# The feed-forward gate of a four-batch block: copies, one Silu and one product per batch in place of a Tanh and two products per block

## The chip, the core and the metric

One core of a Trainium2 chip runs the whole program. The metric is device time in microseconds (us): the time from start to end of one execution. The engines are TensorE (PE in the profile, its weight loads PEld), VectorE (DVE), ScalarE (ACT), GpSimd (POOL) and SyncE (SP). Each runs its own instructions strictly in order, and semaphores join them.

## What is computed

The inputs are `x` (4 batches, 256 rows, 256 columns) and a context (4, 256, 128). The reference adds four terms to `x` in turn, each times `tanh` of a gain. Cut to what matters here:

```
x = x + tanh(g_xattn[0]) * attention(layernorm(x), ctx)          # x1 in the kernel
x = x + tanh(g_ffn[0])   * ffn(layernorm(x))                     # x2
x = x + tanh(g_xattn[1]) * state_space_scan(ctx, layernorm(x))   # y, gated by silu(z)
x = x + tanh(g_ffn[1])   * product_key_experts(layernorm(x))

def ffn(x):                       # 256 -> 704 -> 256
    g = (x @ gate_w.T) * gate_s
    u = (x @ up_w.T) * up_s
    return ((silu(g) * u) @ down_w.T) * down_s
```

The change touches `silu(g) * u` alone. The scan is over 256 steps, 256 channels and 16 states, and depends on the context, not on `x`.

## The kernel before

After a front stage (projections, softplus, the first attention) comes a stage in which four things run side by side: the state-space scan, and, for each batch of 256 rows, the attention of the next batch, the feed-forward of this one, and small layernorm work. After it comes the experts' stage, which the change doesn't touch.

The scan is cut into 64 units, `g` from 0 to 63, of 128 channels by 512 steps (two batches) and one state. It is 16 units (`UNITS`) to each batch `b` of the other work; `now = g - 16*b` is the place within a batch, and "unit 8" below means `now` = 8. For each unit ScalarE computes `exp(delta * A)` into one of three PSUM banks (`decay`, L574), and VectorE scans over it (`scan`, L841). Units of even states are scanned into SBUF (`hk`) and multiplied by C on GpSimd, both units of a state in one operation (L399); those of odd states are scanned in PSUM and multiplied by C on VectorE (`times_c`, L853). GpSimd also makes `dBu` (L392). TensorE adds each product to `y` in PSUM by a transposing matmul (`add_y`, `add_kept`, L1169). `decay(g)` waits until unit g-3 has left its bank: the scan for an even state, the product for an odd one.

The feed-forward of a batch has six blocks of 128 hidden channels (the last of 64). `gate_up(b, i)` on TensorE writes gate and up values of block `i` side by side into PSUM bank 6 or 7 by turns (L1193), so that block `i` may start once the banks of block `i-2` were read. ScalarE's `gate` computes Tanh of half the scaled gate value (L584); VectorE's `hidden` makes `hdn` of it in two steps (L859, L862), since silu(z) = z/2 * (1 + tanh(z/2)). `down_x2` (L1202) multiplies all six blocks by the down weights, and VectorE adds the result to `x` (`x2`, L868).

The order on each engine is written by hand. On ScalarE and VectorE the loop over `g` places side work by tables: `GATES[b][i]` is the unit at which block i's `gate` and `hidden` stand, `MAXES` and the offsets to it place the next batch's row maximum, exponentials (`softmax_exp`, unit 5 in batches 1 and 2), `copy_xlT`; `SHARES` and its offsets place `normalise` (L454, unit 8) and `copy_attT` (L476, unit 9); `X1_AT` places `x1` (L742), `X2_AT` places `x2`. `copy_zT` (L561) stands at unit 12. In batch 0 most of these stand one or two units later. TensorE's order is in the loop over `b`.

## Time and profile before

| | |
|---|---|
| median of 3 runs | 383.44 us (381.09 to 385.42) |
| the profiled execution | 381.97 us, span of its instructions 380.2 us |
| VectorE busy | 300.2 us, 79% of the span |
| TensorE busy | 317.6 us, 84% |
| ScalarE busy | 147.0 us, 39% |
| GpSimd busy | 141.9 us, 37% |
| the stage with the scan | 46.65 us to about 187 us of the span |

Busy time is summed over the whole span. The 1.8 us between the span and the execution's time lie around the instructions. GpSimd is busy in the scan's stage and nearly idle in the experts' stage.

### The profile page before, as it was taken

What the parts mean: (1) busy time and instruction counts of PE and PEld (TensorE: products, weight loads), DVE (VectorE), ACT (ScalarE), POOL (GpSimd) and SP (SyncE); (2) the same over time, 40 slices, a digit from 0 to 9 for tenths busy, and PEclk for the clock granted to TensorE, in tenths of its full rate; (3) what the DMA queues carried; (4) which work ended last, traced back from release to release, by engine and by line L of the source; (5) the groups of instructions that cost most, each with busy time, mean ns of one, the idle gap of its engine ahead of it and who ended that gap; (6) DMA issues with size and microseconds to landing.
All of it is one profiled execution on the core that took longest, in us unless ns stands there. A gap on an engine that the chain in (4) does not pass through costs nothing.

```text
span 380.2 us, 6288 instructions
## 1 busy us (share of the span) xinstructions
PE 317.6 (84%) x2216; PEld 258.7 (68%) x2216; DVE 300.2 (79%) x767; ACT 147.0 (39%) x269; POOL 141.9 (37%) x114
## 2 busy tenths in 40 slices
PE   5866369979997997698547979789959999999797
...
GB/s 218 232 172 2 2 192 98 123 208 99 231 231 112 145 209 235 113 84 55 0 2 1 0 43 2 43 1 48 24 43 2 30 39 41 0 0 70 43 2 28
DMA packets 21097, 30.62 MB, mean 81 GB/s; under 512 B 3096, under 2 KB 11376, under 8 KB 20816
## 3 DMA queue, kind: packets, MB, share of 16 engines
...
q14 instruction: 11, 0.09, 0.1%
...
## 4 chain that ended last, share of the span: by engine, by line
PE 29%; DVE 14%; issue 2%; DMA 2%; SPq 2%; ACT 1%; POOL 1%; DVEq 0%; ACTq 0%; POOLq 0%
PE ps L1314 11%; PE ps L1294 7%; PE ps L1306 6%; PE ps L1281 3%; PE ps L1267 2%; DVE sb_arena L1025 2%; DMA sb_arena<-sb_arena 2%; SPq L330 2%; DVE sb_arena L927 1%; DVE sb_top L939 1%; DVE sb_topi L944 1%; DVE sb_arena L1033 1%; DVE sb_eq L987 1%; DVE sb_eq L982 1%; DVE sb_picked L991 1%
## 5 line engine op out<-in xcount | busy, mean ns | idle before, releaser
L392 POOL TENSOR_TENSOR sb_arena<-sb_du,sb_arena 128x1024 f32<-128x1024 f32 x31 | 73.7, 2391 | 3.1 <-DVE ps L841 1.6
L1314 PE MATMUL ps<-sb_e_up,sb_arena 128*128 128x256 f32 x256 | 57.1, 382 | 1.3 <-DVE sb_arena L927 1.3
L1294 PE MATMUL ps<-sb_arena,sb_e_down 128*128 128x256 f32 x256 | 56.0, 379 | 0.7 <-ACT sb_du L650 0.7
L1314 PEld LDWEIGHTS ps<-sb_e_up,sb_arena 128*128 128x128 f32 x256 | 48.1, 190 | 8.3 <-DVE sb_arena L927 1.5
L1294 PEld LDWEIGHTS ps<-sb_arena,sb_e_down 128*128 128x128 f32 x256 | 48.6, 190 | 7.4 <-ACT sb_du L650 0.9
L574 ACT ACTIVATE ps<-sb_delta,sb_A 128x512 f32<-128x512 f32 x64 | 43.6, 688 | 20.0 <-DVE sb_arena L853 11.7
L399 POOL TENSOR_TENSOR sb_arena<-sb_arena 128x1024 f32<-128x1024 f32 x16 | 37.7, 2359 | 17.0 <-DVE sb_arena L841 16.7
L841 DVE TENSOR_TENSOR_SCAN sb_arena<-ps,sb_arena 128x512 f32<-128x512 f32 x32 | 38.2, 1210 | 4.7 <-ACT ps L574 4.7
L927 DVE TENSOR_TENSOR sb_arena<-sb_arena,ps 128x2048 f32<-128x2048 f32 x8 | 18.3, 2287 | 29.7 <-PE ps L1306 29.7
L841 DVE TENSOR_TENSOR_SCAN ps<-ps,sb_arena 128x512 f32<-128x512 f32 x32 | 38.9, 1217 | 2.9 <-ACT ps L574 2.9
L656 ACT ACTIVATE sb_arena<-ps 128x512 f32<-128x512 f32 x32 | 19.1, 597 | 54.9 <-PE ps L1294 54.9
L1193 PE MATMUL ps<-sb_x2T,sb_gate_w 128*128 128x256 f32 (+1 forms) x96 | 30.1, 443 | 8.5 <-DVE sb_hdn L862 4.6
L1169 PE MATMUL ps<-sb_ident,sb_arena 128*128 128x128 f32 x256 | 32.4, 275 | 4.5 <-DVE sb_arena L853 4.5
L1306 PE MATMUL ps<-sb_arena 128*128 128x64 bf16 x768 | 26.5, 200 | 11.1 <-DMA sb_arena<-sb_arena 8.5
L1169 PEld LDWEIGHTS ps<-sb_ident,sb_arena 128*128 128x128 f32 x256 | 28.3, 140 | 9.0 <-DVE sb_arena L853 6.2
L1306 PEld LDWEIGHTS ps<-sb_arena 128*128 128x128 bf16 x768 | 25.9, 103 | 12.5 <-issue 7.5
L1193 PEld LDWEIGHTS ps<-sb_x2T,sb_gate_w 128*128 128x128 f32 (+1 forms) x96 | 19.0, 211 | 14.9 <-DVE sb_hdn L862 5.8
L1193 PE MATMUL ps<-sb_x2T,sb_up_w 128*128 128x256 f32 (+1 forms) x96 | 28.3, 423 | 0.0
L650 ACT COPY sb_du<-ps 128x512 f32<-128x512 f32 x16 | 8.6, 589 | 44.2 <-PE ps L1267 44.2
L1202 PE MATMUL ps<-sb_down_w,sb_hdn 128*128 128x256 f32 (+1 forms) x96 | 23.8, 393 | 0.9 <-DVE sb_hdn L862 0.9
L1193 PEld LDWEIGHTS ps<-sb_x2T,sb_up_w 128*128 128x128 f32 (+1 forms) x96 | 20.3, 212 | 4.6
L853 DVE TENSOR_TENSOR sb_arena<-ps,sb_arena 128x512 f32<-128x512 f32 x32 | 22.0, 686 | 1.6
...
## 6 DMA issues: line engine op xcount, KB each, us to landing
...
```

Of the source, the lines that this page charges most:

```text
L392: pool.tensor_tensor(dBu[:, slot], du[:, :, half * HT:half * HT + HT], bbc[:, slot, :].unsqueeze(1).to_broadcast([P, NC, HT]), ALU.mult).t ...
L399: pool.tensor_tensor(mine, mine, cbc[:, slot, :].unsqueeze(1).to_broadcast([P, NC, HT]), ALU.mult)\
L574: act.activation(h_ps[:, g % BANKS, :], delta[:, c, half * HT:half * HT + HT], ACT.Exp, scale=A[:, c * DS + state:c * DS + state + 1]).the ...
L841: dve.tensor_tensor_scan(h, h_ps[:, g % BANKS, :], dBu[:, g // NC % STATES, g % NC, :], 0.0, ALU.mult, ALU.add).then_inc(scanned, 1)
L853: dve.tensor_tensor(hc[:, n % SLOTS, :], h_ps[:, g % BANKS, :], cbc[:, state % STATES, :], ALU.mult)\
L927: dve.tensor_tensor(mine, mine, W_ps.rearrange("p j g r -> p r g j"), ALU.mult)\
L1169: last = pe.matmul(yT_ps[:, t // TB, t % TB, c * P:c * P + P], src[:, t * P:t * P + P], ident[:, :], is_transpose=True, start=False, stop= ...
L1193: last = pe.matmul(ps[0:m, 6 + s, n * S:n * S + S], w[:, k, i * P:i * P + m], x2T[:, k, :], start=(k == 0), stop=(k == DK_F - 1))
L1202: last = pe.matmul(down_ps_v[:, t, :], hdn[0:m, i, t * P:t * P + P], down_w[0:m, i, :], start=(i == 0), stop=(i == NI - 1))
L1294: last = pe.matmul(ps[:, 5 + n % 2, r * S:r * S + S], e_down[:, k, row * NK:row * NK + NK], xnT[:, k, :], start=(k == 0), stop=(k == DK_F ...
L1306: last = pe.matmul(W_ps[:, j], Y[:, s, j, :], XW[:, s, q, :, j], start=(q == 0), stop=(q == PARTS - 1))
L1314: last = pe.matmul(out_ps[s], GT[:, r, s * P:s * P + P], e_up[:, r, :], start=(r == 0), stop=(r == ROWS - 1))
```

## The change

Every block is now copied from PSUM by ScalarE: the gate half times `gate_s` into `hdn`, the up half times `up_s` into a new tensor `ups`. Both copies are `Copy` activations with a scale per partition. When the six blocks of a batch are there, ScalarE applies one Silu over 128x1536 elements of `hdn` in place (`feed`), and VectorE multiplies it by `ups` in one operation (`hidden`, at unit `FEEDS[b]`). Blocks 4 and 5 stand one unit earlier in every batch. TensorE waits for the copies in place of `hdn_ready`, and computes blocks 4 and 5 ahead of the additions to `y` of units 2, 3, 6 and of the kept states.

```diff
-GATES = ((3, 4, 5, 6, 8, 9), (1, 2, 4, 5, 7, 8), (1, 2, 4, 5, 7, 8), (1, 2, 4, 5, 7, 8))
+GATES = ((3, 4, 5, 6, 7, 8), (1, 2, 4, 5, 6, 7), (1, 2, 4, 5, 6, 7), (1, 2, 4, 5, 6, 7))
+FEEDS = (10, 9, 9, 9)
...
-        th = sb("th", [P, 2, S])
-        ga = sb("ga", [P, 2, S])
+        ups = sb("ups", [P, NI, S])
...
+            pool.memset(hdn[:, NI - 1, :], 0.0).then_inc(tail_ready, 1)
+            pool.memset(ups[:, NI - 1, :], 0.0).then_inc(tail_ready, 1)
...
                 act.wait_ge(gu_ps, b * NI + i + 1)
-                if i >= 2:
-
-                    act.wait_ge(hdn_ready, b * NI + i - 1)
-                act.activation(th[0:m, s, :], ps[0:m, 6 + s, 0:S], ACT.Tanh, scale=half_gs[0:m, i:i + 1])\
-                    .then_inc(gate_act, 1)
+                act.activation(hdn[0:m, i, :], ps[0:m, 6 + s, 0:S], ACT.Copy, scale=gate_s[0:m, i:i + 1])\
+                    .then_inc(gate_copied, 1)
+                act.activation(ups[0:m, i, :], ps[0:m, 6 + s, S:2 * S], ACT.Copy, scale=up_s[0:m, i:i + 1])\
+                    .then_inc(gate_copied, 1)
+
+            def feed(b):
+
+                act.wait_ge(gate_copied, (b + 1) * 2 * NI)
+                act.activation(hdn[:, :, :], hdn[:, :, :], ACT.Silu).then_inc(gate_act, 1)
...
+                    if now == GATES[b][NI - 1]:
+                        feed(b)
...
-            dve.tensor_scalar(half_gs[:, :], gate_s[:, :], 0.5, None, ALU.mult).then_inc(front_step, front.one())
-            dve.wait_ge(front_step, front.now())
-            dve.tensor_tensor(both_s[:, :], half_gs[:, :], up_s[:, :], ALU.mult).then_inc(front_step, front.one())
...
-            def hidden(b, i):
-                m, s = chunk(i), i % 2
-                dve.wait_ge(gate_act, b * NI + i + 1)
-                dve.scalar_tensor_tensor(ga[0:m, s, :], th[0:m, s, :], 1.0, ps[0:m, 6 + s, 0:S], ALU.add, ALU.mult)\
-                   .then_inc(ga_scaled, 1)
-                dve.wait_ge(ga_scaled, b * NI + i + 1)
-                dve.scalar_tensor_tensor(hdn[0:m, i, :], ps[0:m, 6 + s, S:2 * S], both_s[0:m, i:i + 1], ga[0:m, s, :],
-                                         ALU.mult, ALU.mult).then_inc(hdn_ready, 1)
+            def hidden(b):
+                dve.wait_ge(gate_act, b + 1)
+                dve.tensor_tensor(hdn[:, :, :], hdn[:, :, :], ups[:, :, :], ALU.mult).then_inc(hdn_ready, 1)
...
-                    for i in range(NI):
-                        if now == GATES[b][i]:
-                            hidden(b, i)
+                    if now == FEEDS[b]:
+                        hidden(b)
...
-                    pe.wait_ge(hdn_ready, b * NI + i - 1)
+                    pe.wait_ge(gate_copied, (b * NI + i - 1) * 2)
...
-                pe.wait_ge(hdn_ready, b * NI + NI)
+                pe.wait_ge(hdn_ready, b + 1)
...
                 gate_up(b, 3)
+                gate_up(b, 4)
+                if more:
+                    turn_xl(b + 1)
+                gate_up(b, 5)
                 add_y(b, 2)
                 add_kept(b, 0)
                 add_y(b, 3)
-                if more:
-                    turn_xl(b + 1)
-                gate_up(b, 4)
-                gate_up(b, 5)
```

ScalarE's instructions in batch 1, from the copy of the turned layernorm (`copy_xlT`) to that of the turned attention (`copy_attT`). Before:

```order
L461 COPY sb_xlT<-ps 128x512
L574 ACTIVATE ps<-sb_delta,sb_A 128x512
L584 ACTIVATE sb_th<-ps,sb_half_gs 128x256
L574 ACTIVATE ps<-sb_delta,sb_A 128x512
L601 DMA sb_e_down<-e_downT 128x2x2048
L584 ACTIVATE sb_th<-ps,sb_half_gs 64x256
L454 ACTIVATE sb_att<-sb_att,sb_row_inv 128x256 x2
L574 ACTIVATE ps<-sb_delta,sb_A 128x512
L476 COPY sb_attT<-ps 128x512
```

The same place after the change:

```order
L464 COPY sb_xlT<-ps 128x512
L578 ACTIVATE ps<-sb_delta,sb_A 128x512
L585 ACTIVATE sb_hdn<-ps,sb_gate_s 64x256
L587 ACTIVATE sb_ups<-ps,sb_up_s 64x256
L593 ACT_TABLE_LOAD
L593 ACTIVATE sb_hdn<-sb_hdn 128x1536
L578 ACT_TABLE_LOAD
L578 ACTIVATE ps<-sb_delta,sb_A 128x512
L609 DMA sb_e_down<-e_downT 128x2x2048
L457 ACTIVATE sb_att<-sb_att,sb_row_inv 128x256 x2
L578 ACTIVATE ps<-sb_delta,sb_A 128x512
L479 COPY sb_attT<-ps 128x512
```

The three `decay` rows (L574, now L578) are those of units 7, 8 and 9. Between the first and the second of them stood one Tanh; now there stand two copies, the Silu, and a table load on either side of it.

VectorE's instructions in batch 1 from the scan of unit 7 to the statistics after `x1`, with what each waits for. Before:

```order
L841 SCALAR_TENSOR_TENSOR ps<-ps,sb_arena 128x512 [waits dbu_ready,da_ready]
L859 SCALAR_TENSOR_TENSOR sb_ga<-sb_th,ps 128x256 [waits gate_act]
L862 SCALAR_TENSOR_TENSOR sb_hdn<-ps,sb_both_s,sb_ga 128x256 [waits ga_scaled]
L853 TENSOR_TENSOR sb_arena<-ps,sb_arena 128x512 [waits y_added,scanned,c_loaded3]
L841 SCALAR_TENSOR_TENSOR sb_arena<-ps,sb_arena 128x512 [waits y_kept,dbu_ready,da_ready]
L859 SCALAR_TENSOR_TENSOR sb_ga<-sb_th,ps 64x256 [waits gate_act]
L862 SCALAR_TENSOR_TENSOR sb_hdn<-ps,sb_both_s,sb_ga 64x256 [waits ga_scaled]
L841 SCALAR_TENSOR_TENSOR sb_arena<-ps,sb_arena 128x512 [waits y_kept,dbu_ready,da_ready]
L742 SCALAR_TENSOR_TENSOR sb_x<-ps,sb_gains,sb_x 128x512 [waits xm_ps]
L695 BN_STATS sb_stats<-sb_x 128x6 [waits x1_ready]
```

The same place after the change:

```order
L848 SCALAR_TENSOR_TENSOR ps<-ps,sb_arena 128x512 [waits dbu_ready,da_ready]
L860 TENSOR_TENSOR sb_arena<-ps,sb_arena 128x512 [waits y_added,scanned,c_loaded3]
L848 SCALAR_TENSOR_TENSOR sb_arena<-ps,sb_arena 128x512 [waits y_kept,dbu_ready,da_ready] x2
L865 TENSOR_TENSOR sb_hdn<-sb_hdn,sb_ups 128x1536 [waits gate_act]
L752 SCALAR_TENSOR_TENSOR sb_x<-ps,sb_gains,sb_x 128x512 [waits xm_ps]
L705 BN_STATS sb_stats<-sb_x 128x6 [waits x1_ready]
```

The two products of each block are gone from among the scans, and one product of 128x1536, both inputs in SBUF, stands behind the scan of unit 9 and ahead of `x1`.

## Rows read from the trace of the kernel before

**Rows 1.** Busy time, batches 0 to 2, each from unit 0 to the next's

```profile
46.65:83.80 37.15, 31.36 (x150) 24.35 (x150) 34.39 (x62) 18.30 (x36) 33.90 (x22) 0.91 0.46 151
83.80:121.42 37.62, 34.16 (x178) 27.70 (x178) 32.17 (x50) 20.74 (x41) 30.98 (x23) 0.93 0.53 172
121.42:157.17 35.75, 32.81 (x196) 27.44 (x195) 32.25 (x49) 20.95 (x42) 30.66 (x21) 1.00 0.53 177
```

Columns: stretch, its length, then busy us (and instructions) of PE, PEld, DVE, ACT, POOL, the granted clock as a share of full speed, DMA share, GB/s.

**Rows 2.** Timeline of ScalarE in batch 1: start us, us, line [idle before <-releaser]

```profile
94.44 0.47 ACT L584 ACTIVATE sb_th<-ps,sb_half_gs 128x256 f32<-128x256 f32 x1 [0.67 <-PE ps L1193]
94.81 0.47 ACT L471 ACTIVATE sb_att<-ps,sb_neg_max 128x256 f32<-128x256 f32 x1
...
97.78 0.70 ACT L574 ACTIVATE ps<-sb_delta,sb_A 128x512 f32<-128x512 f32 x1
...
99.23 0.68 ACT L574 ACTIVATE ps<-sb_delta,sb_A 128x512 f32<-128x512 f32 x1
...
101.14 0.90 ACT L454 ACTIVATE sb_att<-sb_att,sb_row_inv 128x256 f32<-128x256 f32 x2
...
113.36 0.59 ACT L561 COPY sb_u<-ps 128x512 f32<-128x512 f32 x1 [6.34 <-PE ps L1074]
```

**Rows 3.** Timeline of VectorE in batch 1

```profile
89.83 1.23 DVE L841 TENSOR_TENSOR_SCAN ps<-ps,sb_arena 128x512 f32<-128x512 f32 x1 [2.87 <-ACT ps L574]
...
103.14 1.21 DVE L841 TENSOR_TENSOR_SCAN sb_arena<-ps,sb_arena 128x512 f32<-128x512 f32 x1
...
106.23 0.72 DVE L742 SCALAR_TENSOR_TENSOR sb_x<-ps,sb_gains,sb_x 128x512 f32<-128x512 f32 x1
...
108.15 1.20 DVE L841 TENSOR_TENSOR_SCAN ps<-ps,sb_arena 128x512 f32<-128x512 f32 x1
...
114.58 1.22 DVE L841 TENSOR_TENSOR_SCAN sb_arena<-ps,sb_arena 128x512 f32<-128x512 f32 x1 [1.39 <-ACT ps L574]
```

**Rows 4.** Timeline of ScalarE: a table load in the front stage, the Silu of z

```profile
20.41 0.19 ACT L528 ACTIVATE sb_gains<-sb_gains 128x4 f32<-128x4 f32 x1
20.62 1.28 ACT L501 ACT_TABLE_LOAD   x1
21.91 1.15 ACT L501 ACTIVATE sb_arena<-sb_du 128x512 f32<-128x512 f32 x2
...
183.30 1.48 ACT L633 ACTIVATE sb_u<-sb_u 128x1536 f32<-128x1536 f32 x1
```

**Rows 5.** Groups by line: count, busy us, mean ns of one, idle before

```profile
L392 POOL TENSOR_TENSOR sb_arena<-sb_du,sb_arena 128x1024 f32<-128x1024 f32 x31 | 73.7, 2391 | 3.1 <-DVE ps L841 1.6 <-DVE sb_du L784 1.5
...
L862 DVE SCALAR_TENSOR_TENSOR sb_hdn<-ps,sb_both_s,sb_ga 128x256 f32<-128x256 f32 x20 | 9.7, 484 | 0.7
...
L859 DVE SCALAR_TENSOR_TENSOR sb_ga<-sb_th,ps 128x256 f32<-128x256 f32 x20 | 8.0, 400 | 0.0
...
L793 DVE TENSOR_TENSOR sb_down_w<-sb_down_w,sb_dsg 128x1280 f32<-128x1280 f32 x1 | 1.5, 1491 | 0.0
```

**Rows 6.** Timeline of GpSimd and VectorE where the scan begins

```profile
43.29 0.69 DVE L825 TENSOR_TENSOR sb_arena<-sb_du,sb_arena 128x512 f32<-128x512 f32 x1
...
43.33 5.61 POOL L392 TENSOR_TENSOR sb_arena<-sb_du,sb_arena 128x1024 f32<-128x1024 f32 x2 [1.49 <-DVE sb_du L784]
43.90 2.83 DVE L825 TENSOR_TENSOR sb_arena<-sb_du,sb_arena 128x512 f32<-128x512 f32 x1
```

**Rows 7.** Timeline of TensorE: gate matmuls after an idle stretch, down matmuls of batch 1

```profile
55.53 2.07 PE L1193 MATMUL ps<-sb_x2T,sb_gate_w 128*128 128x256 f32 x4 [2.27 <-DVE sb_hdn L862]
...
58.85 1.03 PE L1193 MATMUL ps<-sb_x2T,sb_gate_w 128*128 128x256 f32 x4
...
105.50 5.93 PE L1202 MATMUL ps<-sb_down_w,sb_hdn 128*128 128x256 f32 x24
```

**Rows 8.** Timeline of ScalarE in batches 0 and 2

```profile
58.39 1.09 ACT L448 ACTIVATE sb_xl<-sb_x,sb_shift,sb_rstd 128x256 f32<-128x256 f32 x2 [5.34 <-POOL sb_shift L375]
...
130.98 0.47 ACT L584 ACTIVATE sb_th<-ps,sb_half_gs 128x256 f32<-128x256 f32 x1 [1.88 <-PE ps L1193]
```

**Rows 9.** Timeline of VectorE in batches 0 and 2: `x1` and the scan of unit 10

```profile
73.53 0.73 DVE L742 SCALAR_TENSOR_TENSOR sb_x<-ps,sb_gains,sb_x 128x512 f32<-128x512 f32 x1
...
143.42 1.20 DVE L841 TENSOR_TENSOR_SCAN ps<-ps,sb_arena 128x512 f32<-128x512 f32 x1
```

6 lines of the change are left out of this document (4 added, 2 removed).

## The prediction, made before the changed kernel was run

> **What bounds the kernel now.** I read the busy time of each stretch first. In batches 0 to 2, from unit 0 of one to unit 0 of the next, VectorE is busy 32 to 34 us of 36 to 38, TensorE 31 to 34, GpSimd 31 to 34, ScalarE only 18 to 21 [rows 1]. So VectorE, TensorE and GpSimd share the load almost evenly, and ScalarE has 17 us to spare in a batch. By that table alone the change looks good: it takes work off VectorE and puts it on ScalarE.
>
> The second view is the timelines, and there the reader is to see where VectorE's few idle stretches end. In batch 1 the scan of unit 2 starts after 2.87 us of idle time, that of unit 13 after 1.39 us, and both times the releaser is ScalarE's `decay` [rows 3]. ScalarE itself was waiting then: for layernorm data from GpSimd in batch 0 [rows 8], for TensorE 6.34 us ahead of `copy_zT` in batch 1 [rows 2]. ScalarE's 17 spare us are therefore waits inside an ordered queue. Every `decay` behind such a wait, or behind a long operation, is a scan that can't start. The question is not how much ScalarE has to do, but how long it lets VectorE go without a `decay`, and VectorE can be at most three units behind it, since there are three banks.
>
> **What comes off VectorE.** Each block has one operation of 400 ns and one of 484 [rows 5], 0.88 us; 24 blocks make 21.2 us, 5.3 per batch. The product that replaces them is 128x1536 from SBUF. The nearest row is a product of 128x1280, also SBUF only, of 1.491 us [rows 5]; scaled by 1536/1280 it is 1.79 at most, as part of that row is fixed, and I take 1.8. Four are 7.2 us. Net, VectorE has 14.0 us less to do, 3.5 per batch. The two tiny preparations (`half_gs`, `both_s`) and the two memsets on GpSimd lie in the front stage beside other work; I take them at nothing, and at 0.3 us if that cover fails.
>
> **What goes onto ScalarE.** A copy of 128x256 from PSUM should take what the Tanh of the same form takes: the next operation starts 0.37 us after it [rows 2]. Twelve copies instead of six Tanhs add 6 x 0.37 = 2.2 us per batch. The Silu over 128x1536 has its own row, 1.48 us (z's, the same shape) [rows 4]. The scan's exponential and Silu don't share a table, so a table load stands on each side of it, 1.28 us each [rows 4]. The block from load to load is 1.28 + 1.48 + 1.28 = 4.04 us, in which no `decay` can be given.
>
> In those rows the load starts 0.02 us after the activation ahead of it has ended, and the next activation 0.01 us after the load [rows 4]. The Trainium skill (ScalarE: Activation LUTs, What ACT_TABLE_LOAD costs) puts a switch at 1283 ns for the load and 1380 ns for a drain, 2.66 us together. The row agrees on the load and shows nothing of the drain; by the page's figure, as an estimate, the block would be 6.8 us. The same page advises grouping activations by table set, which speaks against this change.
>
> **Batch 1, walked through.** Block 3's gate matmuls end unhindered before, so ScalarE still begins its gate at 94.44 [rows 2]. `decay` of unit 7 started at 97.78 [rows 2]. Now one more copy of block 3 and both copies of block 4 lie ahead of it, 3 x 0.37 = 1.1: 98.9. Then `decay` 7 (0.6), the copies of block 5 (0.74) and their completion (0.1), the Silu block (4.04): `decay` of unit 8 starts at 104.4, where it was 99.23 [rows 2], and unit 8's scan can start at 105.1. It started at 103.14 [rows 3]: 2.0 us late, although VectorE has less to do. So VectorE's 3.5 us and 2.0 more have turned into waiting for `decay` 8.
>
> After it ScalarE has `normalise` (0.80 in steps, 0.90 in the row [rows 2]), then `decay` 9: unit 9's scan can start at 106.5 and end at 107.65. Only now comes the product, to 109.4, and behind it `x1`, which started at 106.23 [rows 3]. The product also holds back `down_x2` on TensorE, which began at 105.50 [rows 7], and TensorE has idled for 3 us or so before, since `normalise` came late. After an idle stretch of 2.27 us four gate matmuls took 2.07 us, later ones 1.03 [rows 7], so I count the turn and the mix of the attention 1.1 us longer (the mean granted clock of these stretches is 0.91 and 0.93 [rows 1], so parts of them run at the lower level, 1.2 GHz): `x1` and `down_x2` start at about 110.5. The down matmuls take 5.93 us [rows 7]; after them come two additions and the turn of z, then `copy_zT`, which stands ahead of `decay` 13. That chain was there before (`copy_zT` at 113.36, scan 13 at 114.58 after a stall [rows 2, 3]). It moves from 105.5 to 110.5: **5.0 us** for batch 1. VectorE's work from `x1` to unit 12 would be done 2 us earlier than that, so it doesn't set it.
>
> **Batch 2.** The same walk from gate 3 at 130.98 [rows 8] gives unit 10's scan 5.2 us after 143.42 [rows 9], and `down_x2` 5.4 later: **5.5**.
>
> **Batch 0.** Until unit 5 nothing changes, as `decay` 5 waits for GpSimd's layernorm (5.34 us) [rows 8]; what VectorE saves before it is lost in that wait. Block 2's copies come after that, so TensorE, idle until then, starts block 4 at 60.7 and at that slow pace has its eight matmuls done at about 64.2. Copies of block 4, `copy_xlT`, `decay` 8, copies of block 5 to 67.6, the Silu block to 71.7, `decay` 9, unit 9 ends at 73.5, unit 10 at 75.0. Then the product meets a GpSimd product that began when unit 9 ended.
>
> What such a meeting costs: VectorE's product of two SBUF operands at 43.90 took 2.83 us beside GpSimd's, against 0.69 for the same form alone by its neighbour at 43.29; and GpSimd's two took 5.61 [rows 6] where one is 2.39 [rows 5]. They go one after the other. The Trainium skill (SBUF — State Buffer, Who interferes with whom) says the same: an operation of VectorE with two SBUF inputs contends with a GpSimd operation that reads SBUF, and the later one waits for all of the other. The trace agrees. Every other operation of VectorE here among the scans has at most one large SBUF input. Without this rule batch 0 would come out 1.1 us lower.
>
> So the product waits to 76.1 and ends at 77.9, and unit 10's product with C (0.6) and scan 11 (1.1) follow: `x1` at 79.6 where it was 73.53 [rows 9], **6.0**. In the other batches the product follows directly behind the scan that GpSimd too waits for, and is issued first; I take its wait at nothing, with 2.4 as the other end.
>
> **Batch 3** has no attention beside it. ScalarE is far ahead of VectorE until unit 7; the block still stalls unit 8 by some 3 us, against 3.5 saved. I take **0**, bounds -1.5 and +1.5.
>
> TensorE's new order costs nothing that I find: the additions that it puts off are needed only a batch later, by `KEPT` and `SLOTS`.
>
> **The sum.** 6.0 + 5.0 + 5.5 + 0 = 16.5 us. On the profiled execution's 381.97 this is 398.5 us. The median of the runs shown is 383.44, 1.5 above it. Against the median 398.5 is 3.9% slower. The bounds: batch 0 from 4.5 (no meeting, matmuls at full clock) to 7.5; batches 1 and 2 from 3.0 and 3.5 (TensorE at full clock, copies that overlap better) to 6.5 and 7.0 (product waits); with batch 3 together 9.5 to 22.5, so 391.5 to 404.5.
>
> **Rivals.**
> 1. VectorE is the bound, and ScalarE's lead hides the Silu block. If ScalarE reached `decay` 7 as early as its bank allows, VectorE would have units 5, 6 and 7 and two products before it, about 4.8 us against the 5.5 from one `decay` to the next. Then each batch gains 3.5 and loses about 1, and the time is 382 - 10 = 372 us. For it: VectorE's 90% in [rows 1]. Against: from gate 3 to `decay` 7 ScalarE has no idle time that the copies could use, and the stalls in [rows 3] say it isn't ahead.
> 2. Half of that: the stalls are real but cover only what is saved, 380 to 385 us.
> 3. ScalarE's delays reach the scan only in part, because the stall ahead of unit 13 shrinks: +4 to +9.5, 386 to 391.5.
> 4. A table load costs more than its row, because the engine has to empty before it and to fill after it. The nearest bound in the rows is the longest activation beside it, 1.48 us [rows 4]; six loads in the three batches where the block is exposed make 8.9 us, 407 us in all. Against it: the 0.02 and 0.01 us in [rows 4]. By the skill's page named above, with its 1.38 us of drain per switch, this would be the outcome, at 6 x 1.38 = 8.3 us more as an estimate.
> 5. The change doesn't load tables as said. The order of the changed program shows two loads in each batch, so I give it nothing.
>
> **Chances.** The forecast (391.5 to 404.5) 0.70; rival 1 0.06, rival 2 0.08, rival 3 0.09, rival 4 0.07. About 1% is what a measurement of this kernel can tell from no change. Slower by over 1%: 0.70 + 0.09 + 0.07 = 0.86; the same 0.08; faster 0.06. The range that holds the time 8 times in 10 takes in most of rival 3, and above reaches to the upper bound with the 1.5 us by which the median stands above the profiled execution: 387 to 406.
>
> **What would show it.** Right: eight table loads more, 1.28 us each, with the next activation at once; VectorE idle 3 to 6 us ahead of unit 8's scan (9's in batch 0), released by `decay`; `x1` later by 4 to 6 us in batches 0 to 2; TensorE idle ahead of the attention's turn; VectorE's busy time down by 13 to 14 us while the stretch grows. Wrong: VectorE's idle time in the stage unchanged, or the loads' neighbours more than 1 us apart, or the product at 4 us in every batch.

## The result, and the profile after

| | before | after |
|---|---|---|
| median | 382.26 us (380.29 to 385.42, 4 runs) | 401.04 us (400.13 to 401.76, 4 runs) |
| the profiled execution | 381.97 us | 400.84 us, span 399.0 us |
| VectorE busy | 300.2 us | 290.5 us |
| ScalarE busy | 147.0 us | 171.3 us |

The ratio is 1.048, 95% interval 1.040 to 1.056: 4.8% slower. The forecast was 398.5 us, in a range of 387 to 406. An execution that took over 1.5% more than the fastest of its kernel counts as slow and is left out of the medians and ratios below; the profiles of experiments 10 and 12 are of such executions.

**Where the time went.** `x2` is VectorE's addition at the end of a batch's feed-forward. Its start is a good milestone, since it stands in every variant. From the timelines of VectorE, in us:

| | batch 0 | batch 1 | batch 2 | batch 3 |
|---|---|---|---|---|
| start of `x2` before | 81.34 | 115.72 | 151.48 | 183.41 |
| start of `x2` after | 86.97 | 125.47 | 166.40 | 201.63 |
| later by | 5.6 | 9.8 | 14.9 | 18.2 |
| added in this batch | **5.6** | **4.1** | **5.2** | **3.3** |
| forecast | 6.0 | 5.0 | 5.5 | 0 |

The rest of the 18.9 us between the two profiled executions, 0.7, comes after the last `x2`. Three terms came out near their numbers, and the fourth was missed. In two of the three, TensorE's clock helped; this is taken up below.

Busy time by stretch, batches 0 to 2 from unit 0 to the next batch's unit 0, batch 3 to 205.70, behind the last scan (columns as in [rows 1]):

```profile
46.31:89.44 43.13, 34.01 (x153) 26.55 (x153) 32.87 (x51) 24.55 (x45) 35.70 (x22) 0.87 0.42 132
89.44:131.16 41.72, 34.88 (x182) 28.65 (x181) 29.67 (x38) 27.00 (x51) 31.93 (x23) 0.92 0.44 153
131.16:172.09 40.93, 34.09 (x190) 28.16 (x188) 29.57 (x38) 27.06 (x51) 31.96 (x21) 0.92 0.48 154
172.09:205.70 33.61, 26.69 (x131) 20.44 (x129) 26.57 (x31) 21.56 (x33) 24.41 (x15) 0.85 0.18 57
```

Against [rows 1], ScalarE went from 18 to 21 us busy to 24.5 to 27, VectorE from 32 to 34 down to 29.6 to 32.9, and yet each of the first three stretches is 4 to 6 us longer. No engine is near its limit now: this is a chain with waits in it.

ScalarE's timeline in batch 1 (start us, us, line, what) shows the block from load to load:

```profile
103.77 0.48 ACT L587 ACTIVATE sb_ups<-ps,sb_up_s 64x256 f32<-64x256 f32 x1
104.27 1.28 ACT L593 ACT_TABLE_LOAD   x1
...
105.56 1.48 ACT L593 ACTIVATE sb_hdn<-sb_hdn 128x1536 f32<-128x1536 f32 x1
107.06 1.28 ACT L578 ACT_TABLE_LOAD   x1
108.36 0.69 ACT L578 ACTIVATE ps<-sb_delta,sb_A 128x512 f32<-128x512 f32 x1
108.99 0.89 ACT L457 ACTIVATE sb_att<-sb_att,sb_row_inv 128x256 f32<-128x256 f32 x2
```

From 104.27 to 108.36 are 4.09 us, and the neighbours of each load are 0.01 to 0.02 us away: the price from [rows 4], in each of the four batches, with nothing added for a switch. VectorE in the same batch, to be held against [rows 3]:

```profile
109.08 1.22 DVE L848 TENSOR_TENSOR_SCAN sb_arena<-ps,sb_arena 128x512 f32<-128x512 f32 x1 [3.51 <-ACT ps L578]
...
111.63 1.73 DVE L865 TENSOR_TENSOR sb_hdn<-sb_hdn,sb_ups 128x1536 f32<-128x1536 f32 x1
115.45 0.75 DVE L752 SCALAR_TENSOR_TENSOR sb_x<-ps,sb_gains,sb_x 128x512 f32<-128x512 f32 x1 [2.10 <-PE ps L1114]
...
124.33 1.22 DVE L848 TENSOR_TENSOR_SCAN sb_arena<-ps,sb_arena 128x512 f32<-128x512 f32 x1 [1.88 <-ACT ps L578]
```

Unit 8's scan waits 3.51 us for its `decay`, as foreseen. But `x1` then waits 2.10 us for TensorE, long after the scan has caught up: the chain that decides passes through TensorE. There (to be held against [rows 7]):

```profile
109.93 1.12 PE L1075 MATMUL ps<-sb_ident,sb_att 128*128 128x128 f32 x4 [3.94 <-ACT sb_att L457]
...
111.72 3.69 PE L1114 MATMUL ps<-sb_attT,sb_xlT 128*128 128x256 f32 x8
115.25 5.93 PE L1203 MATMUL ps<-sb_down_w,sb_hdn 128*128 128x256 f32 x24
```

and in the kernel before, the same turn and mix:

```profile
102.09 0.66 PE L1074 MATMUL ps<-sb_ident,sb_att 128*128 128x128 f32 x4
...
103.77 1.89 PE L1113 MATMUL ps<-sb_attT,sb_xlT 128*128 128x256 f32 x8
```

The mix of the attention takes 3.69 us instead of 1.89, after 3.94 us in which TensorE waited for `normalise`. The turn took 1.12 us instead of 0.66. The last batch shows the same thing at its worst, on the down matmuls, which took 6.03 us before:

```profile
190.91 10.68 PE L1203 MATMUL ps<-sb_down_w,sb_hdn 128*128 128x256 f32 x24 [4.35 <-DVE sb_hdn L865]
```

The windows of just these stretches have the granted clock in the third column from the end:

```profile
109.90:115.30 5.40, 5.37 (x17) 4.49 (x18) 3.28 (x3) 2.95 (x5) 3.44 (x1) 0.51 0.71 288
115.30:121.20 5.90, 5.90 (x26) 4.16 (x25) 5.27 (x9) 0.00 (x0) 4.44 (x7) 1.00 0.31 89
190.90:201.60 10.70, 10.69 (x25) 7.28 (x26) 6.98 (x7) 4.84 (x5) 4.52 (x2) 0.55 0.00 0
```

So the mix of batch 1 and nearly all of batch 3's down matmuls ran at the lower level, 1.2 GHz, each time behind 4 us of idle TensorE; the down matmuls of batch 1, behind 5 us of work, ran at 2.4 GHz.

**Taking batch 1 apart.** Every start counted from the `x2` of the batch before, in us. The two columns on the right are experiments 1 and 3 below.

| | before | after | no loads | block in the kernel before |
|---|---|---|---|---|
| block 3's gate starts | 13.10 | 11.42 | 11.42 | 11.84 |
| scan of unit 8 | 21.80 | 22.11 | 19.41 | 21.63 |
| `normalise` | 19.80 | 22.02 | 19.31 | 21.89 |
| mix starts, and takes | 22.43, 1.89 | 24.75, 3.69 | 21.59, 1.99 | 24.44, 2.99 |
| down starts | 24.16 | 28.28 | 23.74 | 27.27 |
| next `x2` | 34.38 | 38.50 | 34.06 | 37.48 |

`normalise`, which stands behind the block on ScalarE, is 2.2 us later, and the mix adds 1.8 by its clock. That is the batch's 4.1 us. The scan of unit 8 is only 0.3 us later than before.

The first row shows a difference that no step of the prediction has: the gate of block 3 is 1.3 to 1.7 us earlier in all three variants. In the profile of the kernel before, the opening matmuls of this batch ran partly at the lower clock:

```profile
82.07 1.71 PE L1193 MATMUL ps<-sb_x2T,sb_gate_w 128*128 128x256 f32 x4 [1.58 <-DVE sb_x L868]
83.56 1.91 PE L1193 MATMUL ps<-sb_x2T,sb_up_w 128*128 128x256 f32 x4
```

In the changed kernel these two groups took 1.13 and 1.03 us (87.70 and 88.67), and the first took 1.10 to 1.13 in batch 1 of every experiment but 8. Whether the change or chance set the clock there is open, with one profile of the kernel before. In batch 2 it was the same: block 3's gate starts 15.26 us after `x2` before and 13.81 after. There `normalise` is 3.0 us later than before and the scan of unit 8 is 2.3 us later. Experiment 11, whose program is that of the changed kernel from batch 1 on, drew a slower opening in batch 2 (block 3's gate at 15.50). Its batch 2 took 42.93 us between `x2`s against 35.76 before, 7.2 us more and not 5.2.

Two groups of the profile, with count, busy us and mean ns of one:

```profile
L865 DVE TENSOR_TENSOR sb_hdn<-sb_hdn,sb_ups 128x1536 f32<-128x1536 f32 x4 | 8.0, 1997 | 0.0
L593 ACT ACT_TABLE_LOAD x4 | 5.1, 1283 | 0.1
```

The product's mean hides two cases: 1.73 us in batches 1 to 3 and 2.79 in batch 0. Where it took 1.73, the GpSimd product issued just behind it paid instead: 3.70 us, where the same line took 2.35 before (106.44 in GpSimd's timeline).

```profile
111.86 3.70 POOL L402 TENSOR_TENSOR sb_arena<-sb_arena 128x1024 f32<-128x1024 f32 x1 [4.37 <-DVE sb_arena L848]
```

### The profile page after: what moved, and what is told of

It is laid out like the page before. It is cut to its first block, busy times and chain, and to the rows that moved or that the text cites. A ratio compares the mean times of both kernels' runs of the same rounds, so it can differ in the third digit from the quotient of the medians.

```text
span 399.0 us, 6264 instructions
## 1 busy us (share of the span) xinstructions
PE 325.4 (82%) x2216; PEld 265.6 (67%) x2216; DVE 290.5 (73%) x721; ACT 171.3 (43%) x305; POOL 147.7 (37%) x116
## 3 DMA queue, kind: packets, MB, share of 16 engines
HBM read 25.97 MB, written 1.18 MB: 68 GB/s over the span
## 4 chain that ended last, share of the span: by engine, by line
PE 28%; DVE 13%; issue 3%; DMA 2%; SPq 2%; ACT 1%; POOL 1%; DVEq 0%; ACTq 0%; POOLq 0%
PE ps L1315 11%; PE ps L1295 7%; PE ps L1307 6%; PE ps L1282 3%; DVE sb_arena L1026 2%; DMA sb_arena<-sb_arena 2%; SPq L331 2%; PE ps L1268 1%; DVE sb_arena L928 1%; DVE sb_top L940 1%; DVE sb_topi L945 1%; DVE sb_arena L1034 1%; DVE sb_eq L988 1%; DVE sb_eq L983 1%; DVE sb_picked L992 1%
## 5 line engine op out<-in xcount | busy, mean ns | idle before, releaser
L395 POOL TENSOR_TENSOR sb_arena<-sb_du,sb_arena 128x1024 f32<-128x1024 f32 x31 | 75.0, 2432 | 3.8 <-DVE ps L848 2.3
L578 ACT ACTIVATE ps<-sb_delta,sb_A 128x512 f32<-128x512 f32 x64 | 43.5, 691 | 18.3 <-DVE sb_arena L860 13.6
L402 POOL TENSOR_TENSOR sb_arena<-sb_arena 128x1024 f32<-128x1024 f32 x16 | 41.7, 2608 | 25.9 <-DVE sb_arena L848 25.9
L1194 PE MATMUL ps<-sb_x2T,sb_gate_w 128*128 128x256 f32 (+1 forms) x96 | 28.0, 418 | 6.9 <-ACT sb_ups L587 3.0
L1203 PE MATMUL ps<-sb_down_w,sb_hdn 128*128 128x256 f32 (+1 forms) x96 | 28.5, 449 | 4.3 <-DVE sb_hdn L865 4.3
L1203 PEld LDWEIGHTS ps<-sb_down_w,sb_hdn 128*128 128x128 f32 (+1 forms) x96 | 20.4, 224 | 12.4 <-issue 4.6
L1194 PE MATMUL ps<-sb_x2T,sb_up_w 128*128 128x256 f32 (+1 forms) x96 | 26.6, 402 | 0.0
L1194 PEld LDWEIGHTS ps<-sb_x2T,sb_gate_w 128*128 128x128 f32 (+1 forms) x96 | 18.0, 198 | 12.0 <-DVE sb_x L870 3.8
```

Of the source, the lines that this page charges most:

```text
L395: pool.tensor_tensor(dBu[:, slot], du[:, :, half * HT:half * HT + HT], bbc[:, slot, :].unsqueeze(1).to_broadcast([P, NC, HT]), ALU.mult).t ...
L402: pool.tensor_tensor(mine, mine, cbc[:, slot, :].unsqueeze(1).to_broadcast([P, NC, HT]), ALU.mult)\
L578: act.activation(h_ps[:, g % BANKS, :], delta[:, c, half * HT:half * HT + HT], ACT.Exp, scale=A[:, c * DS + state:c * DS + state + 1]).the ...
L1194: last = pe.matmul(ps[0:m, 6 + s, n * S:n * S + S], w[:, k, i * P:i * P + m], x2T[:, k, :], start=(k == 0), stop=(k == DK_F - 1))
L1203: last = pe.matmul(down_ps_v[:, t, :], hdn[0:m, i, t * P:t * P + P], down_w[0:m, i, :], start=(i == 0), stop=(i == NI - 1))
```

## The experiments

**1. The changed kernel without its table loads.** Tanh is in the table that the scan's exponential uses.

```diff
-act.activation(hdn[:, :, :], hdn[:, :, :], ACT.Silu)
+act.activation(hdn[:, :, :], hdn[:, :, :], ACT.Tanh)
```

> The changed kernel with Tanh in place of the batch's Silu: same operation, same place, but the table of the exponential stays, so the eight table loads go. The gate values are not the reference's. Queue theory (the loss is how late decay 8 comes on ScalarE, in batch 0 decay 9): two loads of 1.28 us less ahead of it in batches 0 to 2, 7.7 us less; TensorE's idle stretch ahead of the attention's turn falls from 3.9 to about 1.4 us, so some of the slow mix returns too (0 to 1.8 each in batches 1 and 2); in batch 3 unit 8 also waits for GpSimd's dBu, so 0 to 3. In all 388 to 393 us. Order theory (TensorE's additions after blocks 4 and 5 are the loss): no change, 400 to 402.

Measured: 388.88 us (386.75 to 391.5), ratio to before 1.023 (1.018 to 1.029). Everything else of the change is still there, so the eight loads, 10.3 us of ScalarE's time, cost 12.2 us of the 18.8 by the medians, and 2.5 of the 4.8% by the ratios. At the last `x2` 6.7 us are left over the kernel before, 4.4 of them added in batch 0 and 2.4 in batch 2. ScalarE's six more copies, its operation over 1536 elements and the product's meeting with GpSimd in batch 0 (2.79 us again) are still there, and no run separates them. TensorE in batch 1:

```profile
105.95 0.66 PE L1075 MATMUL ps<-sb_ident,sb_att 128*128 128x128 f32 x4 [1.24 <-ACT sb_att L457]
...
107.28 1.99 PE L1114 MATMUL ps<-sb_attT,sb_xlT 128*128 128x256 f32 x8 [0.24 <-ACT sb_attT L479]
```

The wait ahead of the turn is 1.24 us instead of 3.94, and the mix is back at 1.99. A load costs its own duration in the chain, and what the idle stretch that it makes does to TensorE's clock. In this variant batch 1 takes as long as before (34.06 us against 34.38), with its earlier opening to help.

**2. Sixteen idle matmuls in each batch, to keep TensorE busy through the wait.**

```diff
+def keep_busy(b):
+    pe.wait_ge(gate_copied, (b + 1) * 2 * NI)
+    for _ in range(16):
+        pe.matmul(ps[:, 7, 0:S], ident[:, :], x2T[:, 0, :], start=True, stop=True)
...
 add_kept(b, 1)
 if more:
+    keep_busy(b)
     turn_att(b + 1)
```

In batch 3 they stand ahead of `down_x2`.

> The changed kernel with 16 matmuls more in each batch, whose result nobody reads, in TensorE's idle stretch ahead of the attention's turn (batch 3: ahead of the down matmuls). If the lower clock after the idle stretch is a cost of its own, the mix of batches 1 and 2 falls from 3.7 to 1.9 us and the down matmuls of batch 3 from 10.7 to 5.9: x1 1.8 us earlier twice, x2 of batch 3 about 3.3 earlier (until its other wait), 7 us in all, 394 us. If TensorE's idle time matters only as a wait, no change: 400 to 402, or a little more.

Measured: 404.24 us (403.52 to 405.86), ratio 1.061. The size of the filler was wrong: the sixteen took 7.07 us where the wait was 3.94, and TensorE itself became late. The clock part showed nevertheless: the mix fell to 1.99 us and batch 3's down matmuls to 5.93. So I halved the filler (experiment 5).

**3. The block alone, put into the kernel before.** Two loads around 1536 elements of Silu on idle memory, ahead of `decay` 8 (9 in batch 0); VectorE keeps its twelve operations per batch.

```diff
+if now == (8 if b == 0 else 7):
+    act.activation(arena[:, 9 * T:10 * T], arena[:, 9 * T:10 * T], ACT.Silu)
+    act.activation(eq[:, :, :, :], eq[:, :, :, :], ACT.Silu)
```

> The kernel before with only the block added: at unit 7 of each batch (8 in batch 0) ScalarE does Silu over 128x1024 and 128x512 of memory that nobody reads, with the two table loads around, 4.1 us. Queue theory: ScalarE's lead over VectorE covers some three of four; decay 8 comes 4.1 us later and scan 8 about 1 us later, normalise and x1 with it 1 to 2 us, per batch; 4 to 7 us in all, 386 to 389 us. If ScalarE's time simply adds: 4 x 4.1 = 16 us, 398. If it hides: 381 to 383.

Measured: 398.30 us (395.97 to 399.31), ratio 1.045 (1.039 to 1.051). That is the number of the theory that I had set against my own. My own said that the `decay`s that ScalarE is ahead by would cover most of it. ScalarE, VectorE and TensorE in batch 1:

```profile
102.54 1.28 ACT L613 ACT_TABLE_LOAD   x1
...
105.42 1.28 ACT L577 ACT_TABLE_LOAD   x1
...
107.70 0.50 ACT L456 ACTIVATE sb_att<-sb_att,sb_row_inv 128x256 f32<-128x256 f32 x1
```

```profile
107.44 1.22 DVE L847 TENSOR_TENSOR_SCAN sb_arena<-ps,sb_arena 128x512 f32<-128x512 f32 x1 [1.02 <-ACT ps L577]
...
113.28 0.75 DVE L748 SCALAR_TENSOR_TENSOR sb_x<-ps,sb_gains,sb_x 128x512 f32<-128x512 f32 x1 [2.67 <-PE ps L1119]
```

```profile
108.65 0.92 PE L1080 MATMUL ps<-sb_ident,sb_att 128*128 128x128 f32 x4 [3.22 <-ACT sb_att L456]
```

The cover exists: with a block of nearly the same length the scan waits 1.02 us. The time is lost all the same, through `normalise`, TensorE's 3.22 us of idle time and a mix of 2.99 us. This is the chain of the changed kernel, with VectorE's work left as it was. The scan of unit 8 isn't later at all (21.63 in the table), though the gates ahead of it were 1.3 us earlier. The block by itself thus makes 17.0 us by the medians of this comparison (398.30 against 381.35), where the whole change makes 18.8. What VectorE is spared doesn't show in the total; no run takes it away from the other changes, the copies above all, so what it is worth stays open.

In batch 3 of this variant the down matmuls took 10.58 us, behind an idle stretch of only 1.97 us:

```profile
188.22 10.58 PE L1208 MATMUL ps<-sb_down_w,sb_hdn 128*128 128x256 f32 x24 [1.97 <-DVE sb_hdn L868]
```

**4. TensorE's new order and the new places of blocks 4 and 5, in the kernel before.**

```diff
 gate_up(b, 3)
-add_y(b, 2)
-add_kept(b, 0)
-add_y(b, 3)
+gate_up(b, 4)
 if more:
     turn_xl(b + 1)
-gate_up(b, 4)
 gate_up(b, 5)
+add_y(b, 2)
+add_kept(b, 0)
+add_y(b, 3)
```

The places in `GATES` are those of the changed kernel, so blocks 4 and 5 also stand one unit earlier on ScalarE and VectorE. The run doesn't separate the two.

> The kernel before with only the changed order: blocks 4 and 5 one unit earlier on ScalarE and VectorE, and on TensorE ahead of the additions to y. Queue theory: nothing is late, 380 to 384 us. Order theory: most of the loss is here, 390 us or more.

Measured: 384.36 us (382.23 to 386.26), ratio 1.011 (1.006 to 1.016). The prediction had put TensorE's order at nothing; in the kernel before both together cost about 1%, and `x1` waits 1.18 us for TensorE in batch 1. Experiment 12 shows that this cannot be carried over as it stands.

**5. Eight idle matmuls instead of sixteen**, otherwise as in experiment 2.

> As a_busy, with 8 matmuls in place of 16, since one of them took 0.43 us and 16 ran 3 us past the end of the idle stretch; 8 take 3.5 us of its 3.3 to 4.4. If the lower clock is a cost of its own: the mix of batches 1 and 2 at 2.0 us in place of 3.7, the down matmuls of batch 3 at 5.9 in place of 10.7, and 1.7 + 1.7 + 3.3 us less in all, 393 to 396. If not: 400 to 402.

Measured: 397.90 us (395.50 to 399.87), ratio 1.040 (1.033 to 1.047), 3.1 us below the changed kernel by the medians, though TensorE has more to do. The two intervals touch (the changed kernel's is 1.040 to 1.056), so the trace has to carry the argument.

```profile
107.88 3.62 PE L1201 MATMUL ps<-sb_x2T,sb_ident 128*128 128x256 f32 x16
111.98 0.66 PE L1075 MATMUL ps<-sb_ident,sb_att 128*128 128x128 f32 x4 [0.48 <-ACT sb_att L457]
...
113.31 1.99 PE L1114 MATMUL ps<-sb_attT,sb_xlT 128*128 128x256 f32 x8 [0.24 <-ACT sb_attT L479]
```

Between the `x2`s, batches 1, 2 and 3 take 36.75, 39.16 and 32.65 us, which is 1.8, 1.8 and 2.6 less than in the changed kernel; batch 0, where the filler comes too late, gives 2.1 back. No load, `decay` or product was changed, and the opening matmuls of batches 1 and 2 ran at the full clock in both, so 6.1 us of what the change added in these three batches came back by keeping TensorE busy alone.

**6. The Silu block moved behind the attention.** `feed` after `copy_attT`, the product after `x1`, ahead of unit 10's scan (11's in batch 0).

```diff
-if now == GATES[b][NI - 1]:
-    feed(b)
...
+if now == FEEDS[b]:          # behind copy_attT
+    feed(b)
...
+if g % UNITS == FEEDS[g // UNITS] + 1:
+    hidden(g // UNITS)
```

> The changed kernel with the same operations, but the Silu and its two loads stand behind normalise and the copy of the turned attention (unit 9, in batch 0 unit 10), and VectorE's product behind x1. Attention theory (the block costs most by holding back normalise, TensorE's turn and mix, hence x1): x1 comes 4 to 6 us earlier in batches 1 and 2; the down matmuls still wait for the product, now after an idle stretch, so x2 gains 0 to 2.6 per batch: 393 to 399 us. Scan theory (the block costs by holding back any decay, wherever it stands): 400 to 403.

Measured: 400.11 us (399.12 to 404.32), ratio 1.051 (1.042 to 1.060): no difference from the changed kernel that can be told, where the theory of the attention's chain had 393 to 399. `x1` of batch 1 does come 6.4 us earlier, 5.2 counted from the `x2` before it, as that chain says:

```profile
109.06 0.75 DVE L752 SCALAR_TENSOR_TENSOR sb_x<-ps,sb_gains,sb_x 128x512 f32<-128x512 f32 x1 [1.32 <-PE ps L1114]
...
111.02 3.15 DVE L865 TENSOR_TENSOR sb_hdn<-sb_hdn,sb_ups 128x1536 f32<-128x1536 f32 x1
```

The waits of the stage, summed (us, times, longest), show where it is given back:

```profile
DVE sb_arena L848 <- ACT ps L578: 17.8, 5, 6.4
PE ps L1203 <- DVE sb_hdn L865: 17.5, 4, 5.2
```

The down matmuls now wait for a product that takes 3.15 us beside GpSimd's; in batch 1 they wait 5.20 us and then take 7.72 us instead of 5.93. In neither of the two places tried are 4 us of ScalarE free; other places were not tried.

**7. The reference's values without a load.** Silu(g) is g/2 times (1 + tanh(g/2)). The up half is copied times `up_s`/2, Tanh runs over 1536 elements, `g*u` is multiplied early, ahead of unit 8's scan, and two operations after unit 9 finish.

```diff
-act.activation(hdn[:, :, :], hdn[:, :, :], ACT.Silu)
+act.activation(th_a, hdn[:, 0:4, :], ACT.Tanh, scale=0.5)
+act.activation(th_b, hdn[:, 4:NI, :], ACT.Tanh, scale=0.5)
...
+dve.tensor_tensor(ups[:, :, :], hdn[:, :, :], ups[:, :, :], ALU.mult)
...
-dve.tensor_tensor(hdn[:, :, :], hdn[:, :, :], ups[:, :, :], ALU.mult)
+dve.scalar_tensor_tensor(hdn[:, 0:4, :], th_a, 1.0, ups[:, 0:4, :], ALU.add, ALU.mult)
+dve.scalar_tensor_tensor(hdn[:, 4:NI, :], th_b, 1.0, ups[:, 4:NI, :], ALU.add, ALU.mult)
```

> The reference's values again, without a table load: the copies as in the changed kernel (up half times up_s/2), one Tanh of half the gate values over 128x1024 and one over 128x512, and VectorE computes z*u over 128x1536 ahead of unit 8's scan and (1 + tanh)*z*u in two operations behind unit 9's. Against the run without loads (388.9 us) VectorE has one product more per batch, 1.8 us, most of it in the wait ahead of unit 8: 0 to 1 us per batch, 389 to 393. If the wait there has gone with the loads: 396.

Measured: 410.53 us (406.91 to 412.90), ratio 1.073 (1.066 to 1.081). I was wrong by 17 us, and the reason stands in VectorE's and TensorE's timelines of batch 1:

```profile
108.83 3.62 DVE L871 TENSOR_TENSOR sb_ups<-sb_hdn,sb_ups 128x1536 f32<-128x1536 f32 x1
...
114.62 1.19 DVE L876 SCALAR_TENSOR_TENSOR sb_hdn<-sb_arena,sb_ups 128x1024 f32<-128x1024 f32 x1
115.74 2.82 DVE L877 SCALAR_TENSOR_TENSOR sb_hdn<-sb_eq,sb_ups 128x512 f32<-128x512 f32 x1
```

```profile
118.61 8.77 PE L1217 MATMUL ps<-sb_down_w,sb_hdn 128*128 128x256 f32 x24 [4.61 <-DVE sb_hdn L877]
```

Two of the three operations with two SBUF inputs lose a meeting with GpSimd, where the changed kernel loses one in batch 0 and none here. The one of 512 elements takes 2.82 us, more than twice its neighbour of 1024, because GpSimd's operation (114.84, 3.17 us) got in between the two. The down matmuls wait 4.61 us for it, and then take 8.77 us.

**8. The projections of the next attention ahead of the opening gate blocks, in the kernel before.** They don't need `x2`, so they can run while it is computed.

```diff
-gate_up(b, 0)
-gate_up(b, 1)
 if b < B - 1:
     project(b + 1)
+if b:
+    pe.wait_ge(x2_ready, b)
+gate_up(b, 0)
+gate_up(b, 1)
...
-    pe.wait_ge(x2_ready, b + 1)
```

> The kernel before with one thing moved: TensorE computes the next batch's projections ahead of blocks 0 and 1 instead of behind them, so that copy_qk on ScalarE, and the decay of unit 2 behind it, wait 2.1 to 2.4 us less. Queue theory (a decay behind a waiting instruction is what idles VectorE): the 2.87 us ahead of scan 2 in batch 1 go, batches 0 and 2 gain little: 2 to 3 us less than before, 378 to 380. If VectorE's idle time there is only moved to a later place: 381 to 382.

Measured: 380.32 us (378.16 to 382.15, 12 runs) against 381.52 (16 runs), ratio 0.996 (0.993 to 0.999). It beats both kernels, by little: the 2.87 us ahead of unit 2's scan in batch 1 are gone [rows 3], and this batch gains 3.0 us at its `x2`, of which 1.6 are left at the last one. How much of the gain is the order's stays open, since in the kernel before the opening blocks of this batch ran partly at the lower clock (1.71, 1.91 and 1.34 us for four matmuls); here the first takes 1.03:

```profile
82.42 1.03 PE L1193 MATMUL ps<-sb_x2T,sb_gate_w 128*128 128x256 f32 x4
```

**9. Silu in batches 0 to 2, Tanh in batch 3.** This and the next are aimed at the term that was missed.

```diff
-act.activation(hdn[:, :, :], hdn[:, :, :], ACT.Silu)
+act.activation(hdn[:, :, :], hdn[:, :, :], ACT.Silu if b < B - 1 else ACT.Tanh)
```

> The changed kernel with its Silu in batches 0 to 2 and Tanh over the same 128x1536 tile in batch 3 (so batch 3 multiplies up by another function's values; it leaves out two of the eight table loads, 2.57 us). In the changed kernel batch 3 grew by 3.3 us, where the prediction had 0. Theory 1, ScalarE's loads set batch 3 too: down's wait for the gate shrinks from 4.35 us by most of 2.57 us, and its matmuls, after a shorter idle stretch, may take less than 10.68 us; the last x2 starts 1.5 to 3.3 us earlier than 201.6, and the kernel takes 397.5 to 399.5 us. Theory 2, the 3.3 us come from the product's place (unit 9, VectorE's queue) and not from the loads: the last x2 stays within 0.7 us of 201.6, and the kernel takes 400.5 to 401.5 us.

Measured: 398.79 us (397.44 to 402.90), ratio 1.047 (1.037 to 1.057); the profiled execution is 397.44, 3.4 below that of the changed kernel. The trace decides more sharply than the times, since until batch 3 both agree within 0.1 us (`x2` of batch 2 at 166.31 and 166.40):

```profile
188.49 6.03 PE L1203 MATMUL ps<-sb_down_w,sb_hdn 128*128 128x256 f32 x24 [1.97 <-DVE sb_hdn L865]
```

```profile
195.55 0.67 DVE L870 TENSOR_TENSOR sb_x<-sb_x,ps 128x512 f32<-128x512 f32 x1
```

The down matmuls start 2.4 us earlier, behind 1.97 us of idle time instead of 4.35, and take 6.03 us instead of 10.68. `x2` is 6.1 us earlier, not 1.5 to 3.3. Theory 1 is right that the loads set batch 3, and its price was too low for this execution: two loads of 1.28 us cost batch 3 6.1 us: 2.4 in the chain and 4.65 at the lower clock, less the 1.0 by which `x2` now starts later than the matmuls' end. Without them batch 3 would be 2.7 us shorter than before (29.24 us between `x2`s against 31.93). Of the 6.1, 3.4 are left at the end: in this execution more matmuls of the experts' stage ran at the lower clock (three groups of 96 took 4.40, 5.30 and 4.51 us instead of 2.96, where the changed kernel's profile has two, of 4.22 and 4.48). The clock puts a scatter of some 3 us on every variant here, and the four times (397.44 to 402.90) overlap those of the changed kernel.

The 2.4 us in the chain are the loads'. The 4.65 at the lower clock are less sure: the full clock came behind 1.95 us of idle time in experiment 5 too (6.03 us), but in experiment 3 the same 24 matmuls took 10.58 us behind 1.97.

**10. The eight idle matmuls in batch 3 alone.**

```diff
     turn_z(b - 1)
+    keep_busy(b)
 down_x2(b)
```

> The changed kernel with eight extra matmuls (identity by a finished tile, into a bank that is free, their result unused) in batch 3 alone, between the turn of z and down, where TensorE idles for 4.35 us. Theory 1, the lower clock of down in batch 3 is the 3.3 us: down's matmuls of batch 3 take 6.0 us instead of 10.68 us once the engine was not idle ahead of them, minus at most 1 us by which the filler may overrun; the last x2 starts 2.5 to 4.5 us earlier than 201.6 and the kernel takes 396.5 to 398.5 us. Theory 2, the lower clock is a by-product and the end of the batch is set by VectorE: the last x2 moves by under 1 us, 400 to 401.5 us. Batches 0 to 2 stay as in the changed kernel in both.

Measured: 403.64 us (399.32 to 404.12), ratio 1.053 (1.043 to 1.063). By its times neither theory came in, and in the profile the down matmuls of batch 3 took 7.67 us behind the filler and 2.66 us of idle time, so this one stays inconclusive. It shows one thing. Up to batch 3 its program is that of the changed kernel, and batch 2 took 44.28 us between `x2`s instead of 40.93, 2.9 us of it because the opening blocks of batch 2 ran like this:

```profile
127.54 2.05 PE L1194 MATMUL ps<-sb_x2T,sb_gate_w 128*128 128x256 f32 x4 [0.77 <-ACT sb_x2T L483]
129.38 1.91 PE L1194 MATMUL ps<-sb_x2T,sb_up_w 128*128 128x256 f32 x4
```

where the changed kernel's profile has 1.10 and 1.03, behind the same waits. So the same instructions with the same idle stretch ahead of them get either clock, from one execution to the next. That filler in batch 3 alone would help is not shown.

**11. Batch 0's product one unit earlier.**

```diff
-FEEDS = (10, 9, 9, 9)
+FEEDS = (9, 9, 9, 9)
```

> The changed kernel with the product of batch 0 one unit earlier (unit 9 instead of 10), where in batches 1 to 3 it took 1.73 us; in batch 0 it took 2.79 us beside a GpSimd operation. Theory 1, the product meets GpSimd by its place: batch 0's product takes about 1.75 us, x2 of batch 0 starts about 1 us earlier (86.0) and the kernel takes 400 to 400.5 us. Theory 2, batch 0 is paced by the attention's chain on TensorE and ScalarE, so a shorter product changes nothing, or the product now waits for the gate, which ends late in batch 0: x2 of batch 0 at 86.5 to 88, 401 to 402 us.

Measured: 400.27 us (398.40 to 401.30), ratio 1.047 (1.039 to 1.055): no difference that can be told.

```profile
74.71 1.73 DVE L865 TENSOR_TENSOR sb_hdn<-sb_hdn,sb_ups 128x1536 f32<-128x1536 f32 x1
```

The product takes 1.73 us instead of 2.79, so the meeting with GpSimd was a matter of its place. In this execution the last gate block came late, and unit 9's scan with it (73.57 instead of 72.19). From that scan to `x2` it is 14.28 us instead of 14.78: of the 1.06 us that the product is shorter, 0.5 arrive at `x2`, since `x1` now waits for TensorE's mix (0.51 us). This is between the two theories, and too small for the times to tell.

**12. The changed kernel with TensorE's order of before.** The diff is experiment 4's, backwards.

> The changed kernel with TensorE's order of before (blocks 4 and 5 of the gate after the second and third additions to y, instead of ahead of them); ScalarE's copies and the Silu keep their places, so they wait for blocks that come later. Theory 1, the new order by itself costs (it took 384.4 us in the kernel before, against 382): the old order gives 399 to 400.5 us. Theory 2, the new order feeds the copies in time, and without it ScalarE waits ahead of the Silu for block 5 (a wait of up to 1.5 to 2.5 us in each of three batches, on the queue that also holds the decays): 403 to 407 us.

Measured: 404.62 us in the fastest of four executions, 410.99 to 412.57 in the others. There is no interval, but even the fastest lies above all four of the changed kernel (400.13 to 401.76), so the direction holds. ScalarE in batch 1:

```profile
105.98 0.47 ACT L585 ACTIVATE sb_hdn<-ps,sb_gate_s 128x256 f32<-128x256 f32 x1 [1.96 <-PE ps L1194]
...
109.62 1.28 ACT L593 ACT_TABLE_LOAD   x1
```

The copies wait 1.96 us for block 4, and the block starts 19.3 us after `x2` instead of 17.3. The new order, which cost about 1% without the block, saves at least 0.9% with it, by that fastest execution, since the block can't start before the last gate value.

## Why the prediction was right where it was, and where it failed

**The mechanism.** A block of 4 us on an ordered queue, not the work that leaves VectorE, sets the outcome: right. Experiment 1 takes the loads away and 12.2 us go; experiment 3 adds the block alone and gets 17 of the 18.8. Rival 1 (372 us) fell with the 3.51 us wait of unit 8's scan. Rival 2 (380 to 385), stalls that cover only what is saved, fits VectorE's queue in batch 1, where that scan came 0.3 us late, and fell with the time, because TensorE was later than VectorE. Rival 3 (386 to 391.5) lies under every run of the changed kernel. The tables are loaded as said, four times each way (rival 5).

**The size of the block.** Forecast 4.04 us, measured 4.09. Rival 4 wanted more than the row of a load. Its neighbours are 0.01 to 0.02 us away in all eight cases. In experiment 9 the same stretch without loads took 1.39 us (181.99 to 183.38), 2.70 less, so a load costs 1.35 us, with the 0.1 us by which two activations in a row overlap. The drain of 1380 ns for each switch that the Trainium skill gives (ScalarE: Activation LUTs, What ACT_TABLE_LOAD costs) isn't there, so by this trace a switch costs 1.28 to 1.35 us, and not 2.66. Its advice to keep the tables together is borne out by experiment 1, at 12.2 us for eight loads.

**Batch 1, 5.0 forecast, 4.1 measured.** The number is near, but steps were off, and they cancel in part. (a) The prediction had `decay` of unit 7 1.1 us later, because of three more copies: by the `x2` of batch 0 it came 0.6 us earlier than before (15.82 against 16.44). The first four groups of gate matmuls, which ran partly at the lower clock before, took the full clock here:

```profile
87.70 1.13 PE L1194 MATMUL ps<-sb_x2T,sb_gate_w 128*128 128x256 f32 x4 [1.63 <-DVE sb_x L870]
88.67 1.03 PE L1194 MATMUL ps<-sb_x2T,sb_up_w 128*128 128x256 f32 x4
```

so the projections began 4.29 us after `x2` instead of 5.97. (b) It had unit 8's scan 2.0 us late: it was 0.3 late. These two are one: the 1.7 us by which the opening was earlier are also the difference between 1.1 later and 0.6 earlier, and between 2.0 and 0.3. Apart from the clock of the opening, which the prediction took as unchanged, the walk along ScalarE's queue was right. (c) It had the turn and the mix 1.1 us longer: the turn grew by 0.46 and the mix by 1.80. The idle stretch was 3.94 us, not the 2.27 us of the row that I had priced it from [rows 7]. What decided was `normalise` behind the block, plus the clock. The prediction named both, but let the scans and the product set the start of `x1` and of the down matmuls. The product ended at 113.36, 1.9 us before the down matmuls began, so it held nothing back here. That (a) and (b) took off about as much as (c) lacked is luck.

**Batch 0, 6.0 and 5.6; batch 2, 5.5 and 5.2.** Both lie within half a microsecond. Batch 2's is partly luck, since its opening ran at either level from one execution to the next: here it began the projections 4.90 us after `x2` instead of 6.34, and with the opening nearly as before (experiment 11) the same batch cost 7.2. In batch 0 the walk held in its parts: block 4 from 60.7 to 64.2 at the slow pace (measured 60.50 to 64.18), unit 9's scan done at 73.5 (73.41). The product of batch 0 met GpSimd (2.79 us) as said. That in the other batches VectorE's product is issued first and waits for nothing held too (1.73 us each), and the wait went to GpSimd (3.70 us), by which no scan of batch 1 was late. The Trainium skill (SBUF — State Buffer, Who interferes with whom) says that the order of issue decides which of the two waits. Experiments 7 and 11 show both sides: 1.73 us when VectorE's was first, up to 3.62 when it came second.

**Batch 3, 0 forecast, 3.3 measured: the step that failed.** "The block still stalls unit 8 by some 3 us, against 3.5 saved. I take 0, bounds -1.5 and +1.5." VectorE's account did balance: its last scan ahead of `x2` ended at 198.07, 31.7 us after the `x2` before, against 32.0 in the kernel before. I left out TensorE, which in batch 3 has no attention to do and therefore idles from 186.6 to 190.9, until the product is there. The down matmuls behind it took 10.68 us instead of 6.03, and `x2` waited 3.56 us for them. I had the effect in hand: the prediction counts it for the turn and the mix in batch 1. I didn't ask the same question of the other matmuls that stand behind a longer wait. Experiment 9 bears it out in one execution: without the loads, 6.03 us, and `x2` 6.1 us earlier. That the lower clock follows from the length of the wait alone is not shown, as experiment 3 had 10.58 us behind 1.97.

**TensorE's order, "costs nothing that I find".** Too simple. With the new places of blocks 4 and 5, but without the block, it costs about 1% (experiment 4); with the block it saves at least 0.9% (experiment 12).

**VectorE's busy time** fell by 9.7 us, forecast 13 to 14. The groups give 13.2: those of the two old products are gone (21.2 us), and the new one makes 8.0. The rest is in how busy time is counted: operations that follow each other directly overlap by some 0.08 us (the scan at 110.49 ends at 111.71, the product starts at 111.63), and that is counted once. Summed over all of VectorE's groups the overlap was some 26 us before and 22 after, with 46 fewer operations.
